# Attention and routed FFN layer in fp32: block-diagonal keys filled by DMA from one eviction a half

## What was changed

The eight copies of 32 partitions a batch go. ACT evicts each half of the transposed keys once, all 128 partitions, into a new tile kT; SyncE then issues four SBUF-to-SBUF transfers a half (32 partitions, 64 KB each) that put the blocks into k_diag. The transposes of the queries wait for the eviction alone, the first maximum scores of each half for its four transfers. ACT evicts the second half after j = 1 and the first half after j = 13. The load of the bulk of x (4 MB), which SyncE issued, is issued by ACT at its start.

```diff
--- before.py
+++ after.py
@@ -166,6 +166,7 @@
 
 
         k_diag = [sb(f"k_diag{i}", [P, G, HG, T], F32R, held=phase1) for i in range(2)]
+        kT = [sb(f"kT{i}", [P, 2, T], F32R, held=phase1) for i in range(2)]
         xn = sb("xn", [P, TT, D], held=phase1)
         ln_st = sb("ln_st", [P, LNS, 6], held=phase1)
         ln_mv = sb("ln_mv", [P, LNS, 2], held=phase1)
@@ -272,8 +273,8 @@
         hi_copied = sem("hi_copied")
         aug_ready = sem("aug_ready")
         kt_done = sem("kt_done")
-        kdiag_act = sem("kdiag_act")
-        kdiag_dve = sem("kdiag_dve")
+        kT_ready = sem("kT_ready")
+        spread = [sem(f"spread{i}") for i in range(2)]
         qt_done = sem("qt_done")
         qt_shifted = sem("qt_shifted")
         qtmax_ready = sem("qtmax_ready")
@@ -355,12 +356,24 @@
                              (mask_f[:], masks), (eye_f[:], eye), (rw_sb[:], router_w),
                              (rb_sb[:], router_b)):
                 sp.dma_start(dst, src).then_inc(consts_in, 16)
-            sp.dma_start(xs[:, first:, :], xt[:, first:, :]).then_inc(x_rest, 16)
             sp.dma_start(slot_tok, idx_init).then_inc(table_init, 16)
             for dst, src in ((ow1_sb[:], ow1), (ow2_sb[:], ow2.rearrange("(m p) d -> p m d", p=P)),
                              (ob1_sb[:], ob1), (ob2_sb[:], ob2), (b1_sb[:], b1), (b2_sb[:], b2),
                              (tri_f[:], tri), (rank_c[:], rank_table), (tok_id[:], tokens)):
                 sp.dma_start(dst, src).then_inc(late_in, 16)
+
+            def spread_k(b, par, half):
+
+                sp.wait_ge(kT_ready, 2 * b + half + 1)
+                for c in range(HG):
+                    q = slice(32 * c, 32 * c + 32)
+                    sp.dma_start(k_diag[par][q, 2 * half:2 * half + 2, c, :].bitcast(F32),
+                                 kT[half][q].bitcast(F32)).then_inc(spread[half], 16)
+
+            with sp.Fori(0, B // 2) as k:
+                for par in range(2):
+                    for half in range(2):
+                        spread_k(k * 2 + par, par, half)
 
             sp.wait_ge(x1_ready, B)
             sp.dma_start(x1_dram.rearrange("(n p) d -> p n d", p=P), xs).then_inc(x1_stored, 16)
@@ -412,15 +425,6 @@
                 v.tensor_tensor(rope_s[:, :, :, h:], qk[:, :, :, 0:h],
                                 sin_sb[:, :, h:].unsqueeze(2).broadcast_to(half),
                                 ALU.mult).then_inc(rope_parts, 1)
-
-            def spread_k(b, par, half, cs):
-
-                dve.wait_ge(kt_done, 2 * b + half + 1)
-                for c in cs:
-                    q = slice(32 * c, 32 * c + 32)
-                    last = v.tensor_copy(k_diag[par][q, 2 * half:2 * half + 2, c, :],
-                                         ps_w[q, half].rearrange("p (g t) -> p g t", t=T))
-                last.then_inc(kdiag_dve, 1)
 
             def row_max(b, u):
 
@@ -539,8 +543,6 @@
 
                     if f2 and k == 1:
                         row_max(n + 1, 0)
-                    if f2 and k == 2:
-                        spread_k(n + 1, 1 - par, 1, (3,))
                     if f2 and k == 3:
                         row_max(n + 1, 1)
                     if f2 and k == 4:
@@ -574,8 +576,6 @@
                 if f2:
                     row_max(n + 1, 10)
                     row_max(n + 1, 11)
-                if f1:
-                    spread_k(n + 2, par, 0, (2, 3))
                 if f2:
                     shift(n + 1, 1 - par, 1)
                 if b4:
@@ -936,14 +936,11 @@
                     s.copy(a[:, :, 0:NH, 8:16], rope[:, :, 0:NH])
                     s.copy(a[:, :, NH:, 16:24], rope[:, :, NH:]).then_inc(hi_copied, 1)
 
-            def spread_k(b, par, half, c, last_c):
+            def evict_k(b, half):
 
                 act.wait_ge(kt_done, 2 * b + half + 1)
-                q = slice(32 * c, 32 * c + 32)
-                last = s.copy(k_diag[par][q, 2 * half:2 * half + 2, c, :],
-                              ps_w[q, half].rearrange("p (g t) -> p g t", t=T))
-                if c == last_c:
-                    last.then_inc(kdiag_act, 1)
+                wait(act, spread[half], 16 * HG * b)
+                s.copy(kT[half][:], ps_w[:, half].rearrange("p (g t) -> p g t", t=T)).then_inc(kT_ready, 1)
 
             def evict_q(b, half, dst, shifted, ready):
 
@@ -986,15 +983,11 @@
                     if has(n):
                         exps(n, j)
                     if f2 and j == 1:
-                        spread_k(n + 1, 1 - par, 1, 0, 2)
+                        evict_k(n + 1, 1)
                     if b2 and j == 1:
                         evict_oT(n - 1, 3)
                     if f1 and j == 1:
                         evict_xnT(n + 2)
-                    if f2 and j == 1:
-                        spread_k(n + 1, 1 - par, 1, 1, 2)
-                    if f2 and j == 2:
-                        spread_k(n + 1, 1 - par, 1, 2, 2)
                     if f2 and j == 3:
                         evict_q(n + 1, 1, qT_max, 0, qtmax_ready)
                     if has(n) and j == 6:
@@ -1014,11 +1007,9 @@
                     if b4 and j == 12:
                         evict_xn2T(n - 3)
                     if f1 and j == 13:
-                        spread_k(n + 2, par, 0, 0, 1)
+                        evict_k(n + 2, 0)
                     if has(n) and j == 13:
                         evict_oT(n, 2)
-                    if f1 and j == 13:
-                        spread_k(n + 2, par, 0, 1, 1)
                     if f1 and j == 15:
                         evict_q(n + 2, 0, qT_max, 0, qtmax_ready)
                     if f2 and j == 15:
@@ -1030,6 +1021,9 @@
                         act.wait_ge(late_in, 16 * 9)
                         hidden_relu(i, i)
 
+            first = 3 * TT
+            act.dma_start(x_sb[:].rearrange("p (n d) -> p n d", d=D)[:, first:, :],
+                          x.rearrange("(n p) d -> p n d", p=P)[:, first:, :]).then_inc(x_rest, 16)
             steady(act, step)
 
             with act.Fori(1, STEPS2 // 2) as k2:
@@ -1120,8 +1114,7 @@
                     pe.wait_ge(rope_parts, after)
                     pe.wait_ge(vraw_ready, after)
                 else:
-                    pe.wait_ge(kdiag_act, 2 * b + half + 1)
-                    pe.wait_ge(kdiag_dve, 2 * b + half + 1)
+                    pe.wait_ge(kT_ready, 2 * b + half + 1)
                 aug_T(par, 0, half).then_inc(qt_shifted if shifted else qt_done, 1)
 
             def max_scores(b, par, u):
@@ -1129,6 +1122,7 @@
                 g, k = divmod(u, 3)
                 if u in (0, 6):
                     pe.wait_ge(qtmax_ready, 2 * b + 1 + u // 6)
+                    pe.wait_ge(spread[u // 6], 16 * HG * (b + 1))
                 wait(pe, max_done, 12 * b + u - 1)
                 bank = ps_a[u % 2][:]
                 if k == 0:
```

## The computation

```python
x = x + layernorm(attention(layernorm(x)))          # this change acts in attention
x = x + layernorm(ffn(layernorm(x)))                # 8 experts, capacity 160, top 1; the rest takes a dense FFN

def attention(x):                                   # x: (32, 256, 128) f32; 16 heads of 8
    q, k, v = (x @ W.T for W in (Wq, Wk, Wv))
    q, k = rotary(q), rotary(k)
    s = q @ k.T * 8 ** -0.5
    s = where((j > i) | (j < i - 127), -inf, s)     # causal, window 128
    return softmax(s) @ v @ Wo.T + bo
```

## Baseline

| | |
|---|---|
| median of 3 runs | 944.39 us (942.83 to 944.53) |
| profiled execution: own time, span | 942.99 us, 941.3 us |
| busy, share of the span | PE 84%, PE weight loads 63%, DVE 83%, ACT 63%, POOL 59% |
| 400 to 447 us (two steps and a bit): busy | PE 42.74, weight loads 31.99, DVE 42.48, ACT 33.99, POOL 28.84 us of 47 |
| granted clock there, DMA share there | 1.00, 0.00 |
| PE waits between 100 and 700 us, the largest | L1203 for DVE at L463: 37.5 us in 27 times |

### One profiled run, no edit

One profiled execution on the slowest core, in us unless ns is written; L12 is line 12 of the kernel. 1 busy time (PEld: TensorE's weight loads), 2 busy tenths in 40 slices (PEclk: granted clock), 3 DMA queues, 4 the chain that ended last, 5 costly groups with the idle time before them and its releaser, 6 DMA issues.

```text
span 941.3 us, 23514 instructions
## 1 busy us (share of the span) xinstructions
PE 793.2 (84%) x6290; PEld 590.8 (63%) x6290; DVE 783.5 (83%) x2516; ACT 589.6 (63%) x1349; POOL 551.1 (59%) x1345
## 2 busy tenths in 40 slices
PE   1799999889999989999999898999999789996470
PEld 0466766666666666666666666666667367765470
DVE  7778899899989888898999898989886688884681
ACT  1477777777777777777777677777776324341351
POOL 5266666666666566666666666666567137776424
PEclk9999999999999999999999999999999799999595
DMA  9000000000000000000000000000000281111210
GB/s 262 10 1 1 2 1 1 0 0 0 0 0 0 0 0 0 0 0 0 0 0 0 0 0 0 0 0 0 0 1 2 58 257 45 34 45 30 55 52 21
DMA packets 27521, 20.71 MB, mean 22 GB/s; under 512 B 4384, under 2 KB 22560, under 8 KB 27488
## 3 DMA queue, kind: packets, MB, share of 16 engines
q1 hardware_dynamic: 24368, 18.97, 7.0%
q0 software_dynamic: 3120, 1.35, 0.7%
HBM read 11.24 MB, written 9.08 MB: 22 GB/s over the span
## 4 chain that ended last, share of the span: by engine, by line
PE 42%; DVE 18%; issue 16%; ACT 13%; POOL 8%; DMA 1%; DVEq 0%; POOLq 0%; ACTq 0%
PE ps_o L1164 6%; PE ps_a L1140 6%; ACT k_diag L943 6%; PE ps_a L1141 5%; PE ps_w L1105 5%; POOL slot_tok L866 5%; PE ps_w L1098 5%; ACT probs L959 4%; DVE xn L512 4%; PE ps_s L1151 4%; PE ps_s L1152 3%; DVE neg_max L435 3%; PE ps_o L1169 3%; DVE at L512 2%; PE ps_b L1181 2%
## 5 line engine op out<-in xcount | busy, mean ns | idle before, releaser
L818 POOL TENSOR_SCALAR_AFFINE_SELECT probs<-probs 128x256 f32<-128x256 f32 x512 | 213.2, 416 | 258.2 <-ACT probs L959 255.0
L435 DVE TENSOR_REDUCE neg_max<-ps_a 128x2 f32<-128x512 f32 (+1 forms) x384 | 260.7, 686 | 50.1 <-PE ps_a L1141 44.0
L959 ACT ACTIVATE probs<-ps_s 128x384 f32<-128x384 f32 x512 | 245.1, 494 | 69.9 <-PE ps_s L1152 63.9
L1141 PE MATMUL ps_a<-k_diag,qT_max 128*128 128x512 f32 x384 | 224.9, 586 | 0.0
L1151 PE MATMUL ps_s<-qT,k_diag 128*128 128x256 f32 x512 | 181.4, 354 | 6.3 <-ACT probs L959 6.2
L1140 PE MATMUL ps_a<-mask_sb,eye_b 128*128 128x512 bf16 x384 | 150.3, 391 | 8.8 <-ACT qT_max L951 5.2
L821 POOL TENSOR_SCALAR_AFFINE_SELECT probs<-probs 128x128 f32<-128x128 f32 x512 | 149.2, 291 | 0.0
L1152 PE MATMUL ps_s<-qT,k_diag 128*128 128x256 f32 x512 | 143.3, 280 | 0.0
L1151 PEld LDWEIGHTS ps_s<-qT,k_diag 128*128 128x128 f32 x512 | 97.4, 190 | 36.2 <-ACT probs L959 20.6
L1105 PE MATMUL ps_w<-eye_r,aug 128*128 128x128 f32 x768 | 93.0, 252 | 19.7 <-ACT k_diag L943 8.1
L1152 PEld LDWEIGHTS ps_s<-qT,k_diag 128*128 128x128 f32 x512 | 97.3, 190 | 17.3
(11 more groups left out here) (156 smaller groups left out, 1480.3 us busy)
## 6 DMA issues: line engine op xcount, KB each, us to landing
x_dram<-x_sb SPq DMA_DIRECT2D x1, 4096.0 KB, 16.8
out_x<-fin SPq DMA_DIRECT2D x16, 256.0 KB
w_sb<-in_w SPq DMA_DIRECT2D x8, 256.0 KB, 4.2
slot_tok<-lot_tok,lot_slot POOLq DMA_INDIRECT x64
mask_f<-in_masks SPq DMA_DIRECT2D x1, 512.0 KB, 3.7
ow_sb<-in_ow SPq DMA_DIRECT2D x2, 256.0 KB, 4.4
b_sb<-in_b SPq DMA_DIRECT2D x1, 512.0 KB, 4.2
x_sb<-in_x SPq DMA_DIRECT2D x1, 384.0 KB, 3.3
```

Source lines behind the costliest of these rows:

```text
L435: v.tensor_reduce(o, i, AX.X, ALU.max, negate=True).then_inc(max_done, 1)
L818: gp.affine_select(out=d, in_=d, compare_op=ALU.is_ge, fill=zero, base=0, pattern=[[0, 2], [1, P]], channel_multiplier=-1)
L959: s.activation(probs[j % NPB][:], ps_s[j % 2][:, P:4 * P], ACT.Exp, scale=SM_SCALE).then_inc(exp_done, 1)
L1141: mm(bank, q, keys, start=False, stop=True).then_inc(sa_done, 1)
```

## On the chip

Change in run time: +6.8%.

The changed kernel takes 1006.72 us (median of 4 runs, 1005.80 to 1013.26), the kernel before 944.19 us in the same comparison: ratio 1.0677, 95% interval 1.0638 to 1.0717, 62.5 us slower. The forecast was 948 us, range 925 to 972.

The account below looks back on a forecast made before the run. A loop through all engines was taken to bound the kernel, no engine being full. Nearly +0.2 us a step times 30 gave +5: 944.4 + 5 + 2 (load) - 3 (edge steps), about 948 us, range 925 to 972.

Parts of the forecast that it names:

- a loop through PE, DVE and ACT sets the step: Steady part: no engine is full; a loop through all engines sets the 22.06 us batch, and the first-half transfers join it.
- I estimate 3.3 us for the last of four: Before the first maximum scores: last of four 64 KB transfers lands at 435.9 instead of 435.48, adding 0.4 us a step.
- 0.25 us comes back: Ahead of the query transposes (L1105): their wait for k_diag, 8.1 us over 32 batches, goes, 0.25 us each.
- +2 us: Kernel start: the 4 MB load, issued by ACT, shares the DMA engines with the constants, costing perhaps 2 us.
- Perhaps 3 us back: Edge steps: lighter ACT and DVE give back perhaps 3 us in total.
- The rival that made the kernel faster: First maximum scores wait only for qT_max: 0.8 us a step saved, near 920 us; chance of over 0.2% faster 0.38.

## Looking back

### Why the prediction missed, and what costs 62 us

The measured cause: four key transfers are issued one after the other by SyncE, the last lands 3.97 us after the eviction of the transposed keys, TensorE stands still for 2.0 us in each of the steps of one batch, and after that its granted clock is 0.50 to 0.62 for 3.7 us. The step grows from 22.03 to 23.99 us, and the kernel from 944.2 to 1006.7 us. The two profiled executions differ by 69.9 us in span (the changed one was the longest of its four); 57.9 of these lie between the first and the last output-side transposes, those of xn2 (688.1 us against 630.2).

- **That a loop through PE, DVE and ACT sets the step, and that the transfers of the first half lie on it: right.** The wait shows where it was expected, just ahead of the first maximum scores. Taking DVE's copies away gave next to nothing on DVE's part of the loop (6.12 us before, 6.09 after), as forecast.
- **"I estimate 3.3 us for the last of four": too short.** One transfer of 64 KB takes 2.05 us, shorter than the estimate, but SyncE needs 0.63 us to issue each, so the last of four lands after 3 x 0.64 + 2.05 = 3.97 us. The estimate stayed near the latency of one load (3.4 us) and had no term for the issues. The stretch from the output-side transposes to the first maxima grew by 1.28 us instead of 0.4: 0.67 us for the later landing, 0.11 us as the eviction ended later than estimated, and 0.12 us between the landing and the first matmul. With one transfer of the same 256 KB in place of four (all heads into one head's columns, so the scores are not those of the reference), the landing came after 2.58 us, the wait fell to 0.6 us and the kernel took 923.0 us. The Trainium skill, page "DMA: Bandwidth & Descriptors", section "Rules for kernel authors", advises one 128-partition transfer in place of two to separate partition halves, because both use the same DMA engines and serialize. The advice holds in this case, 2.58 us against 3.97; what comes one after the other in this trace is SyncE's issues, 0.63 us each.
- **The step that was missing: what an idle TensorE costs afterwards.** The sum priced the wait and nothing behind it. Behind the 2.0 us without work the granted clock was 0.50 to 0.62 instead of 1.00, and the next piece of work, up to the first values (the matmuls of probabilities and values), took 3.57 instead of 2.07 us: 1.50 us a step, more than the late landing itself. With nine more matmuls in the gap, whose result nothing uses, the clock stayed at 1.00, the same piece took 1.91 us and the kernel 972.7 instead of 1006.7 us, and nothing in that kernel makes the keys land sooner. The wait of 1.4 us for DVE, once a step in every kernel here, was not followed by a fall, nor were those of 0.6 us. The Trainium skill, page "TensorE: Matmul & The Clock Gate", section "What's actually happening", says that a gate sets TensorE's clock by how busy it has been lately, and knows two levels; the trace agrees (1.00 and 0.50, a stretch in between being a mix).
- **"0.25 us comes back": too small, it was 0.79 us.** The forecast took PE's recorded idle time ahead of the query transposes. In the chain of the kernel before, a row of ACT work lay between the values and these transposes; the second fence is PE's own timeline there:

```profile
437.55 0.57 PE ps_o L1164 x8
...
439.07 0.58 ACT k_diag L943
439.66 0.49 ACT probs L959
440.17 0.59 ACT k_diag L943
440.80 0.53 PE ps_w L1105 x4
```

```profile
439.43 0.58 PE L1141 MATMUL ps_a<-k_diag,qT_max 128*128 128x512 f32 x1
440.20 0.39 PE L1151 MATMUL ps_s<-qT,k_diag 128*128 128x256 f32 x1 [0.20 <-ACT probs L959]
440.42 0.28 PE L1152 MATMUL ps_s<-qT,k_diag 128*128 128x256 f32 x1
440.80 0.53 PE L1105 MATMUL ps_w<-eye_r,aug 128*128 128x128 f32 x4
441.18 0.39 PE L1140 MATMUL ps_a<-mask_sb,eye_b 128*128 128x512 bf16 x1
```

  From the first values at 437.55 to PE's eighth row at 446.80 it took 9.25 us, after the change 8.46. PE's timeline shows the same gain: from the start of its first line to the start of its last it is 1.75 us, and between the same two matmuls of the changed kernel 0.94 us (434.16 to 435.10). The recorded idle time understates such a wait, because the records of one matmul and the next overlap: only 0.20 us is put down as idle ahead of L1151, yet L1151 starts 0.77 us after L1141, where a matmul that waits for nothing follows it after 0.42. And part of the wait was one for an exponential that stood behind a key copy on ACT, which the forecast did not count. With the second half alone filled by DMA, where the transfers have time, this gain stood by itself: 925.6 us, 18.6 us faster than before.
- **The load moved to ACT, "+2 us": the first matmul came 4.56 us later** (15.03 to 19.59), because the constants landed late (the masks 10.7 us after their issue, 3.7 before). Moved back, the kernel took 1004.6 us, with a range that overlaps that of the changed kernel; what it costs at the end stays open within some 2 us.
- **"Perhaps 3 us back" in the edge steps (the first and last ones, where the pipeline is not full): not in this kernel.** In the profiled execution PE needed 113.3 us from its first matmul to the first output-side transposes, against 107.5 before. With the second half alone filled by DMA it needed 104.5 us, so some 3 us do come back there where the first half keeps its old copies, and the late first half takes more than that away. Behind the last output-side transposes the profiled execution took 1.7 us more than before; why, was not looked into.

Per step the terms for the late landing, the clock and the copies were forecast as +0.4, 0 and -0.25 us, and measured as +1.28, +1.50 and -0.79. The rival that made the kernel faster had the four transfers landing in 2.3 us; with 1.9 us of issues ahead of the last one and 2.05 us for its landing that could not come about.

### What to carry to other kernels

A copy moved from an engine to DMA is paid in latency: count from the data's readiness one issue for each transfer that is issued ahead of the last one (0.63 us here), plus the landing of the last (2.05 us for 64 KB), and ask where the reader stands. With transfers only where the reader came five heads later the kernel won 18.6 us; with those as well whose reader came sooner than the landing, it took 81 us more than that. When the reader is TensorE, add what its clock gives up after an idle stretch, and split a change like this by the slack of each part.

### What the runs showed of the hardware

- Four transfers of 32 partitions and 64 KB, SBUF to SBUF, took 3.95 us from the first issue to the last landing; one of 128 partitions and 256 KB took 2.56 us. The Trainium skill, page "DMA: Bandwidth & Descriptors", section "Anatomy of one DMA — SWDGE (gpsimd) path", gives a fixed 2.0 us plus the bytes over 436 GB/s for one transfer of GpSimd's path: as an estimate 2.15 and 2.60 us. These transfers of SyncE took 2.05 and 2.56 us, close to it, with the time of the earlier issues on top.
- TensorE stood idle for 1.4 us, was busy for 3.9 us and idle for 2.0 us in each step of 24 us; in the 3.7 us behind the second wait its granted clock was 0.50 to 0.66 in 25 of 26 steps. Whether the 2.0 us alone would do was not tried. 288 more matmuls (4.6% of all) in its place made the changed kernel 34 us faster.
- 256 transfers of 64 KB into SBUF, 22 GB/s, left the durations of these operations on DVE and ACT as they were: the maxima on DVE 685 ns against 686, the exponentials on ACT 496 ns against 494.
